# The null key's small steps once per pair of heads, VectorE's waits inside its instructions, and another order of all items

## The edit

The five kinds of small steps for the null key take both heads of a pair in one instruction, with the semaphores counted in pairs; the spread of the reciprocals stays at two copies, the placing of the null probabilities becomes one. VectorE's helper `wait_apart`, which waited and then incremented an otherwise unused semaphore in an instruction of its own, goes, and its callers wait in the working instruction. `SCHEDULE` is given in another order from end to end; the opening and one piece of the middle are shown. The assignment of some items to VectorE, ScalarE or GpSimd changes with it.

```diff
-    line_net:0 sums_net:0 fill:0 small_constants:0 mean_net:0 centre_net:0 moments_by_part:0 moments_net:0 warm_up:0 stats_x:0
-    line_net:1 split_net:0 warm_up:1 line_net:2 guard_net:0 rest_net:0 line_net:3 stats_x:1 root_net:0 mean_x:0 stats_x:2
-    turn_roots:0 stats_x:3 mean_x:1 mean_x:2 mean_x:3 scale_net:0 root_x:0 null_key:0 hi_hidden:0 scale_net:1 hi_w1:0
-    root_null_key:0 scale_null_key:0 scale_net:2 silu_net:0 hidden_product:0 lo_w1:0@gpsimd hi_hidden:1 lo_hidden:0 hi_hidden:2
-    silu_net:1 shift_x:0 silu_net:2 lo_hidden:1 hi_w1:1 lo_hidden:2 normalise_x:0 hidden_product:1 lo_w1:1@vector normalise_x:1
-    null_key_weights:0 normalise_x:2 scale_net:3 hidden_low:0 hidden_low:1 normalise_x:3 hidden_low:2 turn_x:0 hi_x:0 turn_x:1
-    turn_x:2 null_key_weights:1 null_weights:0 hidden_product:2 hi_hidden:3 hi_x:1 lo_x:0 silu_net:3 lo_x:1 hidden_low:3 hi_wq:0
...
+    small_constants:0 line_net:0 fill:0 sums_net:0 mean_net:0 centre_net:0 moments_by_part:0 moments_net:0 split_net:0 line_net:1
+    line_net:2 guard_net:0 rest_net:0 line_net:3 stats_x:0 root_net:0 stats_x:1 stats_x:2 turn_roots:0 scale_net:0 warm_up:0
+    mean_x:0 warm_up:1 scale_net:1 hi_hidden:0 mean_x:1 silu_net:0 stats_x:3 hi_hidden:1 mean_x:2 mean_x:3 lo_hidden:0 root_x:0
+    hi_w1:0 scale_net:2 silu_net:1 scale_net:3 hidden_product:0 lo_w1:0@gpsimd hi_hidden:2 shift_x:0 hi_hidden:3 lo_hidden:1
+    silu_net:2 silu_net:3 lo_hidden:2 normalise_x:0 null_key:0 hidden_product:1 hi_w1:1 lo_hidden:3 root_null_key:0 normalise_x:1
+    lo_w1:1@vector null_key_weights:0 hi_wq:0 hidden_low:0 hidden_low:1 hidden_low:2 scale_null_key:0 turn_x:0 normalise_x:2
+    lo_wq:0@vector normalise_x:3 hi_x:0 turn_x:1 turn_x:2 hidden_product:2 hi_x:1 lo_x:0 hi_x:2 null_key_weights:1 lo_x:1 hi_wq:1
...
-    scores:10 turn_q:4 first_null_values:0 add_bias:8 null_exponent:1 project_q:7 hi_q:6 drain:0@vector drain:1@scalar add_bias:9
-    drain_q:4 invert:0 lo_q:6@vector exponent:8 add_bias:10 scores:11 scores:12 add_bias:11 exponent:9 scores:13 turn:2 add_bias:12
-    null_distance:2 exponent:10 spread:0 turn:3 drain:2@scalar add_bias:13 turn_q:5 denominator:1 square_q:7 scores:14 invert:1
-    scores:15 drain:3@vector turn:4 spread:1 exponent:11 pv:0 add_bias:14 exponent:12 add_bias:15 exponent:13 pv:1 scores:16 sum_q:7
...
+    exponent:4 add_bias:7 scores:8 scale_q:6 null_distance:0 exponent:5 lo_wo:1@gpsimd scores:9 scores:10 null_exponent:0 turn_q:4
+    drain:0@vector exponent:6 project_q:7 drain:1@scalar add_bias:8 hi_q:6 add_bias:9 drain_q:4 add_bias:10 lo_q:6@vector exponent:7
+    scores:11 exponent:8 scores:12 denominator:0 add_bias:11 turn:2 invert:0 exponent:9 add_bias:12 spread:0 scores:13 scores:14
+    exponent:10 add_bias:13 scores:15 turn_q:5 square_q:7 add_bias:14 turn:3 drain:2@scalar sum_q:7 exponent:11 turn:4 exponent:12
...
         def slot(p, h):
...
 
+        def slots(p):
+            return slice(slot(p, 0), slot(p, 1) + 1)
+
         def slot_free(n):
...
             def turn_null_probs():
...
                 pe.wait_ge(biased, 2 * T * PAIRS)
-                pe.wait_ge(pnat_ready, H)
+                pe.wait_ge(pnat_ready, PAIRS)
                 for t in range(T):
...
                 if i % T == 0:
-                    wait(act, den_ready, 2 * p + h - HEADSLOTS + 1)
+                    wait(act, den_ready, p - HEADSLOTS // 2 + 1)
                 e = pr[:, s, S_AT[t]:S_AT[t] + S_N[t]]
...
 
-            def null_exponent(p, h):
-
-                s = slot(p, h)
-                act.wait_ge(dn_ready, 2 * p + h + 1)
+            def null_exponent(p):
+
+                s = slots(p)
+                act.wait_ge(dn_ready, p + 1)
                 act.activation(pn[:, s, :], dn[:, s, :], ACT.Exp, scale=-1.0).then_inc(pn_ready, 1)
...
                 elif name == "null_exponent":
-                    null_exponent(*divmod(i, 2))
+                    null_exponent(i)
                 elif name == "drain":
...
 
-            def null_distance(p, h):
-
-                s = slot(p, h)
-                pool.wait_ge(biased, 2 * T * p + T * (h + 1))
-                pool.tensor_tensor(dn[:, s, :], nsn[:, :, 2 * p + h], mn[:, s, :], ALU.subtract).then_inc(dn_ready, 1)
-
-            def denominator(p, h):
-
-                s = slot(p, h)
-                pool.wait_ge(pn_ready, 2 * p + h + 1)
-                pool.wait_ge(exp_done, 2 * T * p + T * (h + 1))
+            def null_distance(p):
+
+                s = slots(p)
+                pool.wait_ge(biased, 2 * T * (p + 1))
+                pool.tensor_tensor(dn[:, s, :], nsn[:, :, 2 * p:2 * p + 2].rearrange("p t h -> p h t"), mn[:, s, :], ALU.subtract
+                                   ).then_inc(dn_ready, 1)
+
+            def denominator(p):
+
+                s = slots(p)
+                pool.wait_ge(pn_ready, p + 1)
+                pool.wait_ge(exp_done, 2 * T * (p + 1))
                 pool.tensor_tensor(den[:, s, :], rs[:, s, :], pn[:, s, :], ALU.add).then_inc(den_ready, 1)
 
-            def spread_sums(p, h):
-
-                s = slot(p, h)
-                pool.wait_ge(rr_ready, 2 * p + h + 1)
+            def spread_sums(p):
+
+                s = slots(p)
+                pool.wait_ge(rr_ready, p + 1)
                 wait(pool, pt_ps, TURNS * (p - 1))
-                pool.tensor_copy(rrw[:, p % 2, :, h * DH:(h + 1) * DH], rr[:, s, :].unsqueeze(2).broadcast_to([P, T, DH])
-                                 ).then_inc(rrw_ready, 1)
-                j, r = p % QS, 2 * (p // QS) + h
-                if p == 0 and h == 0:
+                for h in range(2):
+                    pool.tensor_copy(rrw[:, p % 2, :, h * DH:(h + 1) * DH], rr[:, slot(p, h), :].unsqueeze(2).broadcast_to([P, T, DH])
+                                     ).then_inc(rrw_ready, 1)
+                j, r = p % QS, 2 * (p // QS)
+                if p == 0:
                     pool.wait_ge(pnat_zero, 1)
-                pool.tensor_tensor(pnat[:, :, j * Q + r:j * Q + r + (PARTS - 1) * HQ + 1:HQ], pn[:, s, :].unsqueeze(2).broadcast_to([P, T, PARTS]),
-                                   rr[:, s, :].unsqueeze(2).broadcast_to([P, T, PARTS]), ALU.mult).then_inc(pnat_ready, 1)
+                heads = pnat[:, :, j * Q:j * Q + PARTS * HQ].rearrange("p t (c h) -> p t h c", h=HQ)[:, :, r:r + 2, :]
+                shape = [P, T, 2, PARTS]
+                pool.tensor_tensor(heads, pn[:, s, :].rearrange("p h t -> p t h").unsqueeze(3).broadcast_to(shape),
+                                   rr[:, s, :].rearrange("p h t -> p t h").unsqueeze(3).broadcast_to(shape), ALU.mult).then_inc(pnat_ready, 1)
...
                 elif name == "null_distance":
-                    null_distance(*divmod(i, 2))
+                    null_distance(i)
                 elif name == "denominator":
-                    denominator(*divmod(i, 2))
+                    denominator(i)
                 elif name == "spread":
-                    spread_sums(*divmod(i, 2))
+                    spread_sums(i)
                 elif name == "root_out":
...
         def _(dve):
-            def wait_apart(sem, value):
-
-                dve.wait_ge(sem, value)
-                dve.sem_inc(passed, 1)
-
             def null_key():
...
             def stats_hidden(m):
 
-                wait_apart(z_sum, m + 1)
+                dve.wait_ge(z_sum, m + 1)
                 dve.bn_stats(zbn6[:, m, :], z[:, m, :]).then_inc(z_stats, 1)
...
             def mean_hidden(m):
 
-                wait_apart(z_stats, m + 1)
+                dve.wait_ge(z_stats, m + 1)
                 dve.bn_aggr(zmv[:, m, :], zbn6[:, m, :]).then_inc(z_mv, 1)
...
             def mean_x(t):
 
-                wait_apart(stats, t + 1)
+                dve.wait_ge(stats, t + 1)
                 dve.bn_aggr(mv[:, t, :], bn6[:, t, :]).then_inc(mv_ready, 1)
...
                     wait(dve, pt_ps, TURNS * (p - 2) + GROUPS if p >= 2 else 0)
-                    wait(dve, dn_ready, 2 * p - 2)
-                wait_apart(qk_ps, 2 * T * p + i + 1)
+                    wait(dve, dn_ready, p - 1)
+                dve.wait_ge(qk_ps, 2 * T * p + i + 1)
                 dve.tensor_tensor_reduce(pr[:, s, S_AT[t]:S_AT[t] + S_N[t]], ps_s[i % SBANKS][:, 0:S_N[t]],
...
 
-            def invert(p, h):
-
-                s = slot(p, h)
-                dve.wait_ge(den_ready, 2 * p + h + 1)
+            def invert(p):
+
+                s = slots(p)
+                dve.wait_ge(den_ready, p + 1)
                 dve.reciprocal(rr[:, s, :], den[:, s, :]).then_inc(rr_ready, 1)
...
             def mean_out(t):
 
-                wait_apart(cstats, t + 1)
+                dve.wait_ge(cstats, t + 1)
                 dve.bn_aggr(cmv[:, t, :], cbn6[:, t, :]).then_inc(cmv_ready, 1)
...
                 elif name == "invert":
-                    invert(*divmod(i, 2))
+                    invert(i)
                 elif name == "drain":
```

(84 more changed lines are left out.)

## What the kernel has to compute

```python
xn = ln(x, g_norm)
q = (xn @ Wq).reshape(b, n, 16, 64).transpose(0, 2, 1, 3)
k, v = xn @ Wkv                      # 64 columns each, shared by all heads
k = concat([null_kv[0], k]); v = concat([null_kv[1], v])
q = l2norm(q) * q_scale; k = l2norm(k) * k_scale
sim = einsum('bhid,bjd->bhij', q, k) * 8.0
bias = rel_pos_bias(...)             # 1 -> 512 -> 512 -> 16 network on the distance, ln and silu in each layer
sim = sim + concat([null_attn_bias, bias])
sim = where(causal, -max, sim); sim = where(mask, sim, -max)
attn = softmax(sim)
out = einsum('bhij,bjd->bhid', attn, v)
return x + ln(out.reshape(b, n, 1024) @ Wout, g_out)
```

## Where the time went without the edit

| | before |
|---|---|
| median of 3 runs | 177.46 us (176.73 to 177.52) |
| the profiled execution | 175.08 us |
| its span, slowest core | 173.4 us (cores: 169.9 to 173.4) |
| TensorE matmul busy | 148.0 us, 85% |
| VectorE busy | 122.8 us, 71% |
| ScalarE busy | 106.3 us, 61% |
| GpSimd busy | 84.8 us, 49% |
| chain that ended last | TensorE 58%, ScalarE 9%, GpSimd 9%, DMA 7%, VectorE 6% |

### Profiler output for the unedited kernel

One profiled execution on the slowest core, in us unless ns is written; L12 is line 12 of the kernel. 1 busy time (PEld: TensorE's weight loads), 2 busy tenths in 40 slices (PEclk: granted clock), 3 DMA queues, 4 the chain that ended last, 5 costly groups with the idle time before them and its releaser, 6 DMA issues.

```text
span 173.4 us, 3092 instructions; the slowest of 8 cores (169.9 to 173.4 us)
## 1 busy us (share of the span) xinstructions
PE 148.0 (85%) x924; PEld 106.0 (61%) x924; DVE 122.8 (71%) x318; ACT 106.3 (61%) x252; POOL 84.8 (49%) x149
## 2 busy tenths in 40 slices
PE   0564266898999999979997999999999999999970
PEld 0563053786888977627755565756665776767850
DVE  0283499899898768489779875785867685332883
ACT  3414155992267658699899996695988796222000
POOL 8422395039989985973317981251423133202131
PEclk9999999999999999999999999999999999999999
DMA  1884972034000006703739008952336000000041
GB/s 1 201 286 117 322 248 72 0 80 166 0 0 0 4 11 106 166 4 46 228 38 221 17 21 144 265 122 34 117 38 117 0 2 4 0 0 4 4 180 62
DMA packets 11459, 14.95 MB, mean 86 GB/s; under 512 B 4273, under 2 KB 5106, under 8 KB 11442
## 3 DMA queue, kind: packets, MB, share of 16 engines
q1 hardware_dynamic: 11442, 14.74, 34.2%
HBM read 12.73 MB, written 1.09 MB: 80 GB/s over the span
## 4 chain that ended last, share of the span: by engine, by line
PE 58%; ACT 9%; POOL 9%; DMA 7%; DVE 6%; issue 4%; SPq 4%; POOLq 0%; DVEq 0%; ACTq 0%
PE ps_o L755 11%; PE ps_pt L730 9%; PE ps_g L674 7%; PE ps_g L770 7%; PE ps_s L770 7%; DMA ks_row<-L_cond_k_scale 7%; PE ps_s L720 4%; PE ps_s L721 4%; POOL wq_lo L454 3%; ACT pr L976 3%; POOL rq L1104 2%; PE ps_pt L740 2%; ACT wq_hi L890 2%; PE ps_s L644 2%; POOL pr L1132 1%
## 5 line engine op out<-in xcount | busy, mean ns | idle before, releaser
L1444 DVE CUSTOM_DVE_ANT_0 pr<-ps_s,tb,nsn 128x512 f32<-128x512 f32 (+1 forms) x64 | 33.1, 545 | 13.3 <-PE ps_s L721 12.9
L976 ACT ACTIVATE pr<-pr,mn 128x512 f32<-128x512 f32 (+1 forms) x64 | 35.1, 552 | 2.4 <-DVE mn L1444 2.1
L730 PE MATMUL ps_pt<-ident,pr 128*128 128x128 f32 x160 | 22.3, 274 | 0.9 <-DVE pts L1459 0.9
L1459 DVE COPY pts<-ps_pt 128x512 f32<-128x512 f32 x23 | 15.5, 687 | 9.7 <-PE ps_pt L730 9.0
L755 PE MATMUL ps_o<-pts,v 128*64 128x512 f32 (+3 forms) x128 | 20.8, 445 | 0.0
L730 PEld LDWEIGHTS ps_pt<-ident,pr 128*128 128x128 f32 x160 | 18.3, 141 | 3.6 <-issue 1.9
L720 PE MATMUL ps_s<-ka,qa 128*128 128x512 f16 (+1 forms) x64 | 18.6, 302 | 1.2 <-DVE mn L1444 1.2
L721 PE MATMUL ps_s<-kb,qb 65*128 65x512 f16 (+1 forms) x64 | 18.4, 300 | 0.0
L1104 POOL TENSOR_TENSOR rq<-qssg,half 128x8 f32<-128x8 f32 x8 | 15.0, 1882 | 3.6 <-DVE qssg L1378 3.5
L1156 POOL TENSOR_TENSOR dn<-nsn,mn 128x4 f32<-128x4 f32 x16 | 3.9, 246 | 25.7 <-DVE mn L1444 25.7
L989 ACT ACTIVATE pts<-ps_pt 128x512 f32<-128x512 f32 x17 | 10.0, 594 | 9.4 <-PE ps_pt L730 8.8
(11 more groups left out here) (261 smaller groups left out, 389.4 us busy)
## 6 DMA issues: line engine op xcount, KB each, us to landing
tb<-bias_rows SPq DMA_DIRECT2D x8, 512.0 KB, 6.0
xs<-x SPq DMA_DIRECT2D x8, 256.0 KB, 6.0
qa<-L_cond_Wq SPq DMA_DIRECT2D x4, 512.0 KB, 13.0
xs<-L_cond_Wout SPq DMA_DIRECT2D x4, 512.0 KB, 6.5
pr<-L_cond_w SPq DMA_DIRECT2D x2, 512.0 KB, 8.0
qb<-qa SPq DMA_DIRECT2D x7, 128.0 KB, 2.3
out<-xs SPq DMA_DIRECT2D x3, 256.0 KB, 2.1
tb<-L_cond_b SPq DMA_DIRECT2D x1, 256.0 KB, 8.3
```

The costliest lines, as they stand in the source:

```text
L730: mm = pe.transpose(ps_pt[n % 2][:, col + (t - b) * P:col + (t - b + 1) * P], pr[:, slot(p, h), S_AT[t] + (t - b) * P:S_AT[t] + (t - b + 1 ...
L976: act.activation(e, e, ACT.Exp, bias=mn[:, s, t:t + 1], scale=-1.0, accum_out=rs[:, s, t:t + 1]).then_inc(exp_done, 1)
L1444: dve.tensor_tensor_reduce(pr[:, s, S_AT[t]:S_AT[t] + S_N[t]], ps_s[i % SBANKS][:, 0:S_N[t]], tb[p % 2][:, h, 0:S_N[t]], 1.0, nsn[:, t, 2 ...
L1459: dve.tensor_copy(pts[:, n % PSLOTS, :], ps_pt[m % 2][:]).then_inc(pt_drained[m % 2], 1)
```

## Timing with the edit

Run time went down by 3.2%.

The kernel after takes 172.61 us (median of 4 runs, 169.8 to 174.29) against 177.09 us before (4 runs, 176.59 to 177.52). The ratio is 0.968, 95% interval 0.958 to 0.979: faster by about 5.6 us by the ratio, 4.5 us by the medians. Ratios are taken over undisturbed executions of both kernels, so they differ a little from the ratio of the medians.

What follows compares the result with a forecast made beforehand. The prediction took TensorE to bound the kernel at the pairs of heads, with gaps in the opening. From 177.46 us it took 2.7 us for the opening's order and 0.5 us for the pairs: 174.3 us, range 171.2 to 177.6.

Steps and rivals of the forecast that it cites:

- the main term: In the opening: the null key placed later lets w1's split and x's shift start some 4 us earlier; 2.7 us.
- the small term: In the first pairs of heads, where TensorE has gaps: fewer null key exponentials, small steps and separate waits; 0.5 us.
- The opening's term: In the opening's order: most of TensorE's 4.5 us wait for w1's split given back, counted as 2.7 us.
- The discount: In the opening: some of the 4.5 us kept by weights' splits sharing GpSimd and VectorE with the later null key.
- The way to a slower time: Query projection starts no earlier, joined steps hold up exponentials and transposes some 0.2 us a pair: 179 us; slower, chance 0.12.

## Looking back

### Why the prediction came out as it did

The prediction was a time of 174.3 us, faster by 3.2 us, with a range of 171.2 to 177.6 us; measured were 172.61 us and a ratio of 0.968, 5.6 us. Direction and main cause were right, the main term was too small, and the small term stood on the wrong parts.

**The main cause.** The null key's items stood too early in VectorE's and GpSimd's order. VectorE met the first of them early and stood still until a small vector, the key scale, landed at 19.45 us on the slowest core. The scaling of three of the network's rows, the shift of x and, through a root on GpSimd, the split of w1 stood behind it, and TensorE waited 4.53 us for that split. With only the null key's three items put back into the new kernel, its whole gain went: 177.49 us against 176.88 us before. With only the opening in the new order the old kernel took 172.46 us against 176.78 us, 5.0 us by the ratio of 0.972. On the eight cores of the kernel before, a landing 3.5 us later went with a span 3.2 us longer. The Trainium skill, PSUM — Partial Sum Buffer, section "Engine vs sequencer instructions", calls the queues of ScalarE, VectorE and GpSimd strict FIFO; by that rule the ready work stays behind the waiting one, and the trace agrees: VectorE idled 4.77 us there and scaled the next row at 19.94 us, while in the old kernel with only the null key's items later the same scaling ran at 13.89 us.

**The opening's term was mis-sized: 2.7 us forecast, 5.0 us measured (3.6 to 6.4).** The prediction counted the one wait of 4.5 us and kept a good third of it back for the weights' splits, which share GpSimd and VectorE with the null key. The kernel after kept almost nothing back: TensorE's gaps between 20 and 35 us fell from 5.11 to 0.56 us on core 4 and those of the first 20 us by 0.83 us. And the wait wasn't all. The prediction had both the split and the shift of x start some 4 us earlier; between the slowest cores the split gained 4.2 us and the shift 9.3 us. On the core where the transfer landed early VectorE waited only 0.55 us for it, but three of its steps took 2.3 to 2.5 us each beside GpSimd's work, where they take 0.15 to 0.66 us elsewhere, and that core went from 170.2 to 165.3 us all the same. How the gain splits between the wait and these stretched steps wasn't measured.

**The discount was a real hazard, though.** With the null key moved and nothing else, the median was 175.32 us against 176.78 us. In the profiled execution VectorE's two low parts of wq took 2.35 us on four cores, which spanned 165.3 to 168.3 us, and 4.55 to 6.67 us beside GpSimd's on the other four, which spanned 170.6 to 175.5 us; on three of these four TensorE was also busy 1.7 to 3.2 us longer, at a lower granted clock, so the collision isn't shown to be all of their loss. With the first of the two moved as well, the second collided on six cores (3.4 us instead of 1.22 us), and the ratio was 0.987. In the full new order the second ran ahead of GpSimd's on all cores, in 1.2 to 1.5 us. So the null key's place is necessary, and alone it gave the full gain in one execution of eleven; to have it every time also needs the order of the splits around it. Which of the further items does that is open.

**The pairs: 0.5 us forecast for the steps and waits that go, and these gave nothing that could be measured.** With the steps per head put back the new kernel took 171.58 us, ratio 0.967; with the waits apart put back 172.61 us, ratio 0.973; the new kernel's is 0.968. The prediction counted as many small steps gone on GpSimd as on ScalarE, eight; it was 24. The intervals are about 0.02 wide, so 0.5 us could hide in them. The reason given for most of the steps, that they lie beside a full TensorE, fits this, and nothing shows that the rest were worth more. The order of the pairs, for which the prediction had no term, gave 1.8 us with the old opening (ratio 0.990, interval 0.983 to 0.997). Behind the new opening it took 1.5 us of TensorE's gaps between 62 and 110 us away (3.40 to 1.92 us on core 4); by the ratios it gave 0.7 us there, which lies within the intervals.

**The way to a slower time did not come.** It said that the weights' arrival would hold the query projection back, and that the joined steps, which wait for both heads, would hold up exponentials and transposes. On core 4 the projection's first product came at 31.03 instead of 40.21 us. That isn't 9 us gained, as products of the bias network and others moved with it; the gaps tell what is gained. And with the joined steps split again the time stayed the same (ratio 0.967).

**The clock, for which the prediction had no term, has no price that shows.** In the profiled executions it looks otherwise: between 35 and 62 us the granted clock was 1.00 on all cores before and 0.89 to 0.96 after, behind a stretch in which TensorE was busy for 14.44 of 15 us on core 4. But TensorE's busy time is 148.0 us on average over the cores in both. And over all executions on record the cores' granted clock averages 0.974 in the kernel after and 0.971 to 0.979 in the kernel before. Nor is the filled stretch shown to be the reason: with the new pairs behind the old opening, where TensorE kept gaps of 1.3 to 6.7 us between 20 and 35 us, four cores had 0.94 to 0.95 between 35 and 62 us too.
